# Reordering loads, transposes and statistics ahead of the stage loop of a dynamic-convolution block

## The diff under test

Four things are moved. ScalarE issues the load of the ternary layer's weight before that of the second half of x. VectorE takes the row statistics of the second half of x before the eight ternary adds, not after. The signs alternate between two pairs of slots in the wet buffer, so ScalarE may be two blocks ahead of VectorE's add. SyncE issues all four groups of input transposes before the first transposed read of stage.

```diff
--- before.py
+++ after.py
@@ -206,9 +206,7 @@
                     src_ = bass.AP(xn1_d, (32 + 512 * q_) * C + 128 * cc, [[C, 512], [1, 128]])
                     sync.dma_start(xn1T[:, cc * T + 512 * q_: cc * T + 512 * (q_ + 1)],
                                    src_, transpose=True).then_inc(x1ts[q_], 16)
-                if q_ < 3 and q_ < n_wb:
-                    wet_xbar(q_)
-            for b in range(3 if n_wb > 3 else n_wb, n_wb):
+            for b in range(n_wb):
                 wet_xbar(b)
 
 
@@ -314,16 +312,17 @@
         vector.wait_ge(sems["mrt"], 3)
         vector.tensor_copy(cstb[:, 0:8], ps_at[1][:, 0:8])
         vector.drain().then_inc(sems["bcv"], 1)
-        for q in range(8):
-            vector.wait_ge(sems["tch"], q + 1)
-            vector.tensor_tensor(wtern[:, q * C:(q + 1) * C], wet[:, 0:C],
-                                 wet[:, WET_ROWS_PAD:WET_ROWS_PAD + C], ALU.add).then_inc(sems["tern"], 1)
-
         vector.wait_ge(sems["ldx2"], 16)
         for i in range(8, NT):
             stats_tile(vector, xs[:, i * C:i * C + 512], xs[:, i * C + 512:(i + 1) * C], 1 + i, 128)
         stats_batch(vector, 9, 17, scm1[:, 9:17], scv1[:, 9:17], scq1[:, 9:17], scn1[:, 9:17])
         vector.drain().then_inc(sems["ln1s"], 1)
+        for q in range(8):
+            vector.wait_ge(sems["tch"], q + 1)
+            o_ = (q % 2) * C
+            vector.tensor_tensor(wtern[:, q * C:(q + 1) * C], wet[:, o_:o_ + C],
+                                 wet[:, WET_ROWS_PAD + o_:WET_ROWS_PAD + o_ + C],
+                                 ALU.add).then_inc(sems["tern"], 1)
         vector.wait_ge(sems["rinv1"], 2)
         vector.scalar_tensor_tensor(scn1[:, 9:17], scm1[:, 9:17], -1.0,
                                     scr1[:, 9:17], ALU.mult, ALU.mult)
@@ -393,13 +392,13 @@
                 bass.AP(x_d, 2 * q_ * 128 * C, [[C, 128], [128 * C, 2], [1, C]]),
             ).then_inc(xqs[q_], 16)
         scalar.dma_start(
+            bass.AP(wTf, 0, [[8 * C, 128], [C, 8], [1, C]]),
+            bass.AP(wT_d, 0, [[C, 128], [128 * C, 8], [1, C]]),
+        ).then_inc(sems["ldw"], 16)
+        scalar.dma_start(
             bass.AP(xs, 8 * C, [[NT * C, 128], [C, 8], [1, C]]),
             bass.AP(x_d, 8 * 128 * C, [[C, 128], [128 * C, 8], [1, C]]),
         ).then_inc(sems["ldx2"], 16)
-        scalar.dma_start(
-            bass.AP(wTf, 0, [[8 * C, 128], [C, 8], [1, C]]),
-            bass.AP(wT_d, 0, [[C, 128], [128 * C, 8], [1, C]]),
-        ).then_inc(sems["ldw"], 16)
         scalar.wait_ge(sems["ln1s"], 1)
         scalar.activation(scr1[:, 0:9], scv1[:, 0:9], ACT.Ln, bias=cst[:, 0:1])
         scalar.drain()
@@ -435,10 +434,11 @@
         scalar.sem_inc(sems["scell"], 1)
         scalar.wait_ge(sems["bcv"], 1)
         for q in range(8):
-            if q > 0:
-                scalar.wait_ge(sems["tern"], q)
-            scalar.sign(wet[:, 0:C], wTf[:, q * C:(q + 1) * C], bias=cstb[:, 4:5])
-            scalar.sign(wet[:, WET_ROWS_PAD:WET_ROWS_PAD + C], wTf[:, q * C:(q + 1) * C],
+            if q > 1:
+                scalar.wait_ge(sems["tern"], q - 1)
+            o_ = (q % 2) * C
+            scalar.sign(wet[:, o_:o_ + C], wTf[:, q * C:(q + 1) * C], bias=cstb[:, 4:5])
+            scalar.sign(wet[:, WET_ROWS_PAD + o_:WET_ROWS_PAD + o_ + C], wTf[:, q * C:(q + 1) * C],
                         bias=cstb[:, 0:1]).then_inc(sems["tch"], 1)
 
         def exp_act(i):
```

## The computation

```python
xn = layernorm(x)
w = softmax((xn @ w_lin.T).reshape(B, T, 16, 31))        # per token and head
# out[t, h] = sum_k w[t, h, k] * xn[t - 30 + k, h]       (64 channels a head)
x = x + out
delta = 0.7 * mean(abs(weight))
w_t = where(weight > delta, 1, where(weight < -delta, -1, 0)) * alpha
x = x + layernorm(x) @ w_t.T + bias
```

## Where the time went without the edit

| | before |
|---|---|
| median of 2 runs | 439.79 us |
| the profiled execution's own time | 434.01 us |
| its span, slowest core (of 423.2 to 432.3) | 432.3 us |
| TensorE matmul busy | 169.2 us (39%) |
| VectorE busy | 132.0 us (31%) |
| ScalarE busy | 70.6 us (16%) |
| mean granted TensorE clock, slowest core | 0.672 |

### Profiler output for the unedited kernel

The page is one execution under the profiler, slowest core; times in us unless marked ns, Lnnn a source line. Parts: engine busy times, 40 slices in busy tenths (PEclk is TensorE's granted clock), DMA queues, the critical chain, the costliest instruction groups (busy, mean ns, idle before and its releaser), DMA issues.

```text
span 432.3 us, 2991 instructions; the slowest of 8 cores (423.2 to 432.3 us)
## 1 busy us (share of the span) xinstructions
PE 169.2 (39%) x940; PEld 94.6 (22%) x940; DVE 132.0 (31%) x250; ACT 70.6 (16%) x78; POOL 5.8 (1%) x8
## 2 busy tenths in 40 slices
PE   0003005000500714523955709490000299199990
PEld 0000001000100201111645709480000033033330
DVE  1452262282220202220276435473000022023231
ACT  0015017656410100111010000004443000000000
POOL 5000000000000000000000000000000000000000
PEclk9999656555565668566755555555555599779996
DMA  7999840038587779534489999910434454542422
GB/s 228 296 254 324 288 97 0 1 104 266 189 177 163 160 157 196 109 85 97 97 165 145 217 175 161 232 32 7 161 123 130 101 96 100 165 187 99 193 99 98
DMA packets 85544, 64.53 MB, mean 149 GB/s; under 512 B 69008, under 2 KB 70032, under 8 KB 85528
## 3 DMA queue, kind: packets, MB, share of 16 engines
q10 hardware_dynamic: 33136, 48.31, 38.3%
q1 hardware_dynamic: 51288, 15.01, 21.3%
q0 software_dynamic: 1104, 1.02, 1.7%
HBM read 23.14 MB, written 25.40 MB: 112 GB/s over the span
## 4 chain that ended last, share of the span: by engine, by line
DMA 31%; PE 16%; ACTq 14%; SPq 11%; DVE 10%; ACT 9%; issue 3%; DVEq 3%
DMA stage<-wpad 12%; DMA wTf<-wT 11%; ACTq L555 10%; SPq L199 8%; PE ps_at L618 5%; DMA wet<-stage 4%; DMA xn2d<-xn2r 3%; SPq L207 3%; PE ps_ff L641 2%; ACT xn2r L536 2%; PE ps_ff L643 2%; ACT wet L440 2%; PE ps_wp L641 2%; PE ps_wp L643 2%; DVE redt L302 2%
## 5 line engine op out<-in xcount | busy, mean ns | idle before, releaser
L591 PE MATMUL ps_wp<-wlTb,xn1T 128*128 128x496 bf16 x128 | 43.9, 521 | 103.5 <-ACT wpad L457 76.9
L618 PE MATMUL ps_at<-wins,wet 128*64 128x64 bf16 x512 | 51.5, 305 | 29.0 <-DMA wet<-stage 16.2
L618 PEld LDWEIGHTS ps_at<-wins,wet 128*64 128x64 bf16 x512 | 50.7, 216 | 30.1 <-issue 30.1
L641 PE MATMUL ps_ff<-wtern,xn2T 128*128 128x512 bf16 x64 | 26.9, 421 | 61.2 <-DMA xn2T<-xn2d 51.9
L591 PEld LDWEIGHTS ps_wp<-wlTb,xn1T 128*128 128x128 bf16 x128 | 15.9, 128 | 131.1 <-issue 127.3
L336 DVE TENSOR_REDUCE sumc<-wpad 128x16 f32<-128x496 bf16 x16 | 10.7, 667 | 92.2 <-ACT wpad L457 92.2
L383 DVE TENSOR_TENSOR outst<-ps_ff,xs 128x512 f32<-128x512 f32 x16 | 10.3, 687 | 71.5 <-PE ps_ff L645 47.8
L346 DVE TENSOR_TENSOR xs<-ps_at,xs 128x1024 f32<-128x1024 f32 x16 | 19.6, 1224 | 29.1 <-PE ps_at L618 29.1
L643 PE MATMUL ps_ff<-wtern,xn2T 128*128 128x512 bf16 x64 | 26.8, 418 | 0.0
L137 DVE BATCH_NORM_STATS2 statsw<-xs 128x6 f32<-128x512 f32 x32 | 22.0, 688 | 14.7 <-DMA xs<-x 13.3
L457 ACT ACTIVATE wpad<-ps_wp,cstb 128x496 bf16<-128x496 f32 x16 | 10.0, 674 | 97.0 <-DMA stage<-wpad 72.4
(11 more groups left out here) (83 smaller groups left out, 90.6 us busy)
## 6 DMA issues: line engine op xcount, KB each, us to landing
stage<-wpad ACTq DMA_DIRECT2D x16, 512.2 KB, 7.3
wins<-xn1d ACTq DMA_DIRECT2D x16, 512.0 KB, 11.5
out<-outst ACTq DMA_DIRECT2D x8, 1024.0 KB, 4.0
xs<-x ACTq DMA_DIRECT2D x1, 4096.0 KB, 36.8
wTf<-wT ACTq DMA_DIRECT2D x1, 4096.0 KB, 48.2
xn2d<-xn2r ACTq DMA_DIRECT2D x4, 1024.0 KB, 4.2
xn1d<-xn ACTq DMA_DIRECT2D x3, 1024.0 KB, 4.4
xs<-x ACTq DMA_DIRECT2D x2, 1024.0 KB, 10.5
```

The lines of the kernel that those rows point to most:

```text
L591: mm = tensor.matmul(pw[:, 0:F], xn1T[:, cc * T + i * 128:cc * T + (i + 1) * 128], wlTb[:, cc * F:(cc + 1) * F], start=(cc == 0), stop=(cc ...
L618: mm = tensor.matmul(pa[64 * jj:64 * jj + 64, h * R:(h + 1) * R], lhsT, rhs, start=True, stop=True)
L641: tensor.matmul(fb[0][:], lhs, wtern[:, cc * C:cc * C + 512], start=(cc == 0), stop=False)
```

## Expected

The prediction took one chain to bound the kernel: weight load, sign loop, LN1 scaling, then eight rounds of exp, normalise and stage write. Gains of 10 and 11 us, 21 off the profiled 434.0, gave 413 us, range 405 to 424.

## Measured

New time over old: 0.9691, so faster.

The changed kernel takes 419.49 us (median of 11 runs, 417.43 to 431.51) where the kernel before takes 432.98 (10 runs, 428.93 to 444.53). The ratio is 0.9691, with a 95% interval of 0.9637 to 0.9745: faster by 3.1%, or 13.5 us by the medians. Some executions of either kernel run some per cent longer on one die; every ratio here leaves them out, a median of all runs doesn't.

The account below looks back on a forecast made before the run.

Parts of the forecast that it names:

- The first term: Weight load to first exp: reduction starts near 39 us, not 50.91, first exp at about 102, not 112.05; gain 10 us.
- The forecast sign loop: ScalarE's signs start near 52 us, pairs follow at 2.3 us, not 3.1, and the loop ends near 79, not 87.9.
- The second term: Third round's exp: with all input transposes first, its 22.02 us projection wait falls to the normal 11.16; gain 11 us.
- The way named as the strongest to the other side: Eight rounds: input transposes and stage writes overlap, stretching each round by 3 us; kernel ends at 437 us; slower given 0.03.
- The reasoning that stage reads may start later without harm: Stage reads become later, but aggregation needs them only after the last projection, some 60 us on.

## Review

### Why the prediction was right in direction and range, and short in one term

**The main cause.** The kernel became faster because the load of the ternary layer's weight is issued first and lands some 10 us earlier (38.6 us after issue, against 48.2). The reduction over that weight, the threshold, the sign loop, the scaling and the first exp hang on it in one chain, and from there on nothing catches up. With only this undone, so that the second half of x is loaded ahead of the weight again, the changed kernel took 438.56 us against 438.8 for the kernel before (ratio 0.9992, 0.9926 to 1.0057); with all four parts the ratio is 0.9691. Added to a kernel that had only the new order of SyncE's queue, the new load order took the ratio from 0.9862 to 0.9583, some 12 us.

**The first term: 10 us up to the first exp.** Right. It moved from 113.5 to 103.1 us in the median core, 10.4 us. The forecast sign loop (end near 79 us, with a stop of some 8 us for the statistics) came at 79.38 with a stop of 8.53. That it fits so closely is partly luck: the reduction started at 41.23 us, not 39, as VectorE was held by the load of another weight, and the signs at 54.10, not 52; the pairs of signs then followed each other at 2.08 us, not 2.3, which made up for most of it. What the forecast did not see is that two of the four parts were not needed for it: with the statistics behind the adds and one pair of sign buffers, as before, the first exp came at 102.3 us and the kernel took 420.1 us (ratio 0.9583, 0.9483 to 0.9683), no more than with them. Hiding the adds saves 1.0 us a block, and the stop of 8.53 us for the statistics takes that back.

**The second term: 11 us from the order of SyncE's queue.** This is the step that failed, in size. The forecast took the difference between a 22.02 us stop for the projection and a normal 11.16 us stop for the buffer as won, as if the input transposes cost nothing where they now run. They run beside stage writes, which every next exp waits for. In the slowest core's profile the exps waited 94.4 us in all before (72.4 for stage writes, 22.0 for the projection) and 94.3 after, all for stage writes; the first write took 11.94 us where it had taken 6.57, the third 16.29, where the longest in the chain of waits before had been 10.79. In the median core the seven rounds fell by 4.0 us, from 100.3 to 96.3; between the two slowest cores by 1.8. With the input transposes of three groups left out, the first write fell to 6.91 us and the rounds to 91.0 us, which shows that they stretch the writes. The 16.29 us write ran beside the first two transposed reads of stage, which the new queue order starts late and one right after the other; with these reads held until the last stage write, the third round fell from 18.4 to 12.5 us. The queue order by itself is worth something: alone in the kernel before it gave a ratio of 0.9862 (0.9782 to 0.9942). That is 2.5 to 9.5 us. Together with statistics first and two pairs of sign buffers, but without the load order, nothing was left of it (0.9992), so those two may cost some 5 us there; that is not shown. In the median core the new queue order shortened the seven rounds by 7.8 us alone and by 4.4 on top of the load order. So it is worth less than the 11 forecast, and how much isn't known better.

**The sum.** 21 us were forecast, 13.5 came; the time, 419.49 us, lies inside the range of 405 to 424, 6.5 us above the 413 forecast. The 7 us missing are the part of the second term that came back as longer writes. The way named as the strongest to the other side, each of the rounds longer by 3 us from input transposes beside stage writes, was the right mechanism at a smaller size: leaving the round with the stop aside, the median core's rounds averaged 12.2 us before, and all seven averaged 13.8 after, 1.6 us longer and not 3. The reasoning that stage reads may start later without harm held: from the last stage write to the second norm it was 74.1 us before and 73.0 after.

**What stays open.** The transposes are not the only thing that stretches a stage write. With no transpose at all beside the writes, the rounds still took 96.5 us in the median core. With the batches in reverse order in memory besides, two pairs of neighbouring cores took 84 to 88 us and the other two 104 to 106, for the same instructions; with only the stage reads held, one pair took 82 to 85, one 94 to 96 and two 100 to 105. The time is that of the slowest core, so even a real saving in the rounds of the median core need not reach it. That the two cores of a pair slow each other's writes is the likeliest reading, but it was argued, not shown.

### What to carry to other kernels

When a chain begins with a load, look at what stands ahead of it in the queue: exchanging two transfers of equal size cost nothing here and moved everything behind it by 10 us. When a wait is taken away by moving DMA work, ask what that work will now run beside; if that is a write that each round waits for, the saving comes back as longer writes, and the sum of an engine's waits by line (94.4 before, 94.3 after, in the slowest cores) shows it at once. And compare cores, not only kernels: a gain in the median core counts only as far as the slowest has it too.

### What the runs showed of the hardware that had not been expected

A 1 MB stage write to DRAM took from 5.84 us to 16.29 us, counted from the issue of its second half: 5.84 to 10.94 with no transpose on its core, 11.94 beside input transposes, 16.29 beside the first two transposed reads of stage, issued one after the other. Beside a single such read, in the kernel without three groups of input transposes, it took about 8 us.

With no transpose on the core at all, the same write took 5.85 us on core 0 and 9.16 on core 4 in one execution, and in other runs the slow and the fast cores came in pairs of neighbours (0 and 1, 2 and 3, ...), different pairs in different runs, which were on different chips. The Trainium skill, HBM Reference, section "Specifications (TRN2)", says that the two cores of a pair share the bandwidth of one memory domain, and the pairing agrees. The rates don't: about 1.05 MB in 5.85 us is some 180 GB/s at most, in 9.16 us some 115 GB/s (estimates: the first half of a write is issued some 0.6 us before the count starts), both well under the share of about 358 GB/s that the page gives each core when both stream. So the page's share is not what bounds this write; no run here says what does.
